# Second pass of a 1x1 convolution block: normalisation moved to VectorE, seed copies to ScalarE, and a new order between the passes

### Which function is being tuned?

```python
def _L0_conv_ref(x, conv, gamma, beta):
    idx = jnp.arange(IN_C)[None, :] + S * jnp.arange(OUT_C)[:, None]
    kernel = conv[:, 0, 0][idx]
    out = jnp.einsum('bchw,oc->bohw', x, kernel)
    mean = jnp.mean(out, axis=(0, 2, 3), keepdims=True)
    var = jnp.var(out, axis=(0, 2, 3), keepdims=True)
    out = (out - mean) * jax.lax.rsqrt(var + EPS)
    out = out * gamma[None, :, None, None] + beta[None, :, None, None]
    return jax.nn.relu(out)
...
x = x + _L0_conv_ref(_gn(x), L0_conv_conv, L0_conv_gamma, L0_conv_beta)
```

### Which lines change?

In the second pass VectorE normalises all four tiles of a chunk (before, VectorE did two and ScalarE two), and ScalarE makes both seed copies of a chunk (before, VectorE). Two semaphores for the normalised halves become one, and VectorE's normalisation now also waits for GpSimd's low part of the chunk before the last. Between the passes the order changes: VectorE starts its share of the quadratic form before it prepares chunk 1, prepares chunk 2 only after the coefficients, and first finishes both spilled chunks of one trip (l = 5, 6), whose store is now issued ahead of that of the first formed chunks. The ends of ScalarE's and VectorE's streams are adapted.

```diff
...
     assert CT == 4 and FORMED[:2] == [0, 1] and len(RELU_AT) == NF
     TRIP_OF = {l: trip for trip, ls in enumerate(TRIPS) for l in ls}
+    TRIP_SPILLS = [SPILLED.index(l) for l in TRIPS[1] if l in SPILLED]
     RESULTS = [(len(TRIPS) - 1, -1)] + [(trip, 0) for trip in range(len(TRIPS) - 1)]
...
             def pair2(j, first=False, last=False):
-                for q in range(len(TRIPS)):
-                    if first and q == 0:
-                        continue
+                order = [2, 1, *range(3, len(TRIPS))] if first else list(range(len(TRIPS)))
+                for i, q in enumerate(order):
                     store_out(j, q)
...
                         if l in SPILLED and not last:
                             load_y(j + 1, SPILLED.index(l))
-                    if q >= TRIP_LAG and not (first and q == TRIP_LAG):
-                        k, offset = RESULTS[q - TRIP_LAG]
+                    if i >= TRIP_LAG:
+                        k, offset = RESULTS[order[i - TRIP_LAG]]
                         if not (last and offset == 0):
                             reload_x(j + offset + 1, k)
-                    if q < TRIP_LAG and not first:
-                        k, offset = RESULTS[q - TRIP_LAG + len(TRIPS)]
+                    elif not first:
+                        k, offset = RESULTS[i - TRIP_LAG + len(TRIPS)]
                         reload_x(j + offset, k)
...
                     dve.wait_ge(hi_turned[i], 16 * B)
                     dve.wait_ge(lo_turned[i], 16 * B)
-                normalise_low2(0, 0, True)
+                normalise2(0, 0, True)
                 dve.wait_ge(sum_lo_ready, DIRECTS * B)
...
                 for ot in range(CT):
+                    if ot == 1:
+                        prepare_next(0, 0, True, False)
                     dve.wait_ge(v_done, ot + 1)
...
-            def normalise_low2(j, r, first):
+            def normalise2(j, r, first):
...
                 if not (first and r < 2):
                     dve.wait_ge(lo2_ready, NF * j + r - 1)
+                    dve.wait_ge(lo3_ready, NF * j + r - 1)
                 dve.wait_ge(coef2_ready, 2 * j + h + 1)
                 dve.wait_ge(*x_arrival(j, l))
-                for ct in range(CH):
+                for ct in range(CT):
                     last = v.tensor_scalar(g2[:, (NF * j + r) % 2, ct, :], xbuf[:, h, ct, cols(k)], coef[:, h, 0, ct:ct + 1],
                                            coef[:, h, 1, ct:ct + 1], ALU.mult, ALU.add)
-                last.then_inc(g2_low_ready, 1)
+                last.then_inc(g2_ready, 1)
...
                 n = NF * j + r
-                dve.wait_ge(g2_low_ready, n + 1)
-                dve.wait_ge(g2_high_ready, n + 1)
+                dve.wait_ge(g2_ready, n + 1)
                 if not (first and r < 2):
...
                 v.tensor_tensor(split[:, (NF * j + r) % SPLITS, 1, 0:CH], g2[:, (NF * j + r) % 2, 0:CH],
                                 split[:, (NF * j + r) % SPLITS, 0, 0:CH], ALU.subtract).then_inc(lo2_ready, 1)
-
-            def seed2(j, r, row, early):
-
-                if not early:
-                    dve.wait_ge(added, CH * (NF * j + r - 2) + row + 1)
-                dve.wait_ge(both2_done, CH * (NF * j + r) + row + 1)
-                v.tensor_copy(bank2(NF * j + r, 2 * row + 1)[:, 0:N], bank2(NF * j + r, 2 * row)[:, 0:N]).then_inc(seeded2, 1)
...
                 if not (last and r == NF - 1):
-                    normalise_low2(j + (r + 1) // NF, (r + 1) % NF, first and r + 1 < NF)
+                    normalise2(j + (r + 1) // NF, (r + 1) % NF, first and r + 1 < NF)
                     sum_x2(j + (r + 1) // NF, (r + 1) % NF, first and r + 1 < NF)
...
                         continue
                     r = FORMED.index(l)
-                    before, r_before = j + (r - 1) // NF, (r - 1) % NF
                     before2, r_before2 = j + (r - 2) // NF, (r - 2) % NF
                     if not (first and r < 2):
-                        seed2(before, r_before, 0, first and r < 3)
+                        add_formed(before2, r_before2, 0)
                     if not (first and r < 2):
-                        add_formed(before2, r_before2, 0)
-                    if not (first and r == 1):
                         prepare_next(j, r, first, last)
-                    if not (first and r < 1):
-                        seed2(before, r_before, 1, first and r < 3)
                     if not (first and r < 2):
                         add_formed(before2, r_before2, 1)
-                    if r + 1 in ADD_AT and not (first and r < 2):
+                    if r + 1 in ADD_AT and not (first and ADD_AT[r + 1] in TRIP_SPILLS):
                         add_spilled(j, ADD_AT[r + 1], 0)
-                    if r in ADD_AT:
-                        if first and r == 2:
-                            add_spilled(j, ADD_AT[r], 0)
+                    if r in ADD_AT and not (first and ADD_AT[r] in TRIP_SPILLS):
                         add_spilled(j, ADD_AT[r], 1)
                     if first and r == 0:
+                        quadratic_form()
+                        batch_coefficients()
+                        for spill in TRIP_SPILLS:
+                            for half in range(2):
+                                add_spilled(j, spill, half)
                         prepare_next(j, 1, first, last)
-                        quadratic_form()
-                        seed2(j, 0, 0, first)
-                        batch_coefficients()
...
             for j in range(1, PAIRS):
                 pair2(j, last=j == PAIRS - 1)
-            seed2(j, NF - 1, 0, False)
-            add_formed(j, NF - 2, 0)
-            seed2(j, NF - 1, 1, False)
-            add_formed(j, NF - 2, 1)
-            for row in range(CH):
-                add_formed(j, NF - 1, row)
+            for r in range(NF - 2, NF):
+                for row in range(CH):
+                    add_formed(j, r, row)
...
                     act.wait_ge(hi_turned[i], 16 * B)
                     act.wait_ge(lo_turned[i], 16 * B)
-                normalise_high2(0, 0, True)
+                coefficients_for(0, 0)
...
                 a.copy(coef[:, h, 0:2], coef_all[:, image]).then_inc(coef2_ready, 1)
-            def normalise_high2(j, r, first):
-                l, n = FORMED[r], NF * j + r
-                h, k = l // NCH, l % NCH
-                if r == 0 or FORMED[r - 1] // NCH != h:
-                    fetch_coefficients(2 * j + h, h)
-                    act.wait_ge(coef2_ready, 2 * j + h + 1)
-                if not (first and r < 2):
-                    act.wait_ge(lo3_ready, n - 1)
-                act.wait_ge(*x_arrival(j, l))
-                for ct in range(CH, CT):
-                    last = a.activation(g2[:, (NF * j + r) % 2, ct, :], xbuf[:, h, ct, cols(k)], ACT.Identity,
-                                        bias=coef[:, h, 1, ct:ct + 1], scale=coef[:, h, 0, ct:ct + 1])
-                last.then_inc(g2_high_ready, 1)
+            def coefficients_for(j, r):
+                l = FORMED[r]
+                if r == 0 or FORMED[r - 1] // NCH != l // NCH:
+                    fetch_coefficients(2 * j + l // NCH, l // NCH)
+
+            def seed2(j, r, row, early):
+
+                if not early:
+                    act.wait_ge(added, CH * (NF * j + r - 2) + row + 1)
+                act.wait_ge(both2_done, CH * (NF * j + r) + row + 1)
+                a.copy(bank2(NF * j + r, 2 * row + 1)[:, 0:N], bank2(NF * j + r, 2 * row)[:, 0:N]).then_inc(seeded2, 1)
...
             def make_hi2(j, r):
-                act.wait_ge(g2_low_ready, NF * j + r + 1)
-                act.wait_ge(g2_high_ready, NF * j + r + 1)
+                act.wait_ge(g2_ready, NF * j + r + 1)
                 a.copy(split[:, (NF * j + r) % SPLITS, 0, 0:CT], g2[:, (NF * j + r) % 2]).then_inc(hi2_ready, 1)
...
                                  scale=bn_a[:, ot:ot + 1]).then_inc(relu_ready, 1)
-            def relu_spilled(j, r):
+            def relu_spilled(j, r, spills):
                 for spill, ot in RELU_AT[r]:
+                    if spill not in spills:
+                        continue
                     if ot == 0:
...
             def pair2(j, first=False, last=False):
                 for r in range(NF):
+                    before, r_before = j + (r - 1) // NF, (r - 1) % NF
                     before2, r_before2 = j + (r - 2) // NF, (r - 2) % NF
...
                         act.wait_ge(bvar_ready, 1)
                         a.activation(b_std[:, :], b_var[:, :], ACT.Sqrt).then_inc(bstd_ready, 1)
+                        seed2(j, 0, 0, first)
+                        act.wait_ge(bn_ready, 1)
+                        seed2(j, 0, 1, first)
+                        for r0 in range(NF):
+                            relu_spilled(j, r0, TRIP_SPILLS)
+                        relu(before2, r_before2, 0)
+                    if not (first and r < 2):
```

(25 more changed lines are left out.)

### What did one profiled run look like?

The page is one execution under the profiler, slowest core; times in us unless marked ns, Lnnn a source line. Parts: engine busy times, 40 slices in busy tenths (PEclk is TensorE's granted clock), DMA queues, the critical chain, the costliest instruction groups (busy, mean ns, idle before and its releaser), DMA issues.

```text
span 2689.4 us, 41045 instructions
## 1 busy us (share of the span) xinstructions
PE 2520.8 (94%) x13892; PEld 1356.8 (50%) x13892; DVE 2414.3 (90%) x3895; ACT 2218.9 (83%) x2722; POOL 1626.4 (60%) x740
## 2 busy tenths in 40 slices
PE   1999999999999999999998989999999999999998
PEld 0555555555555555555554444444444444444444
DVE  7898988989898888989857999999999999999998
ACT  4777777787777778777774999999999999999998
POOL 2666666666666666666662555555555555555554
PEclk9999999999999999999999999999999999999999
DMA  8999999999999999999993899999999999999997
GB/s 281 262 281 278 278 283 279 276 281 276 278 279 286 276 277 278 276 279 278 284 270 111 337 378 386 387 376 385 380 388 390 374 388 388 377 380 379 382 386 296
DMA packets 706255, 853.94 MB, mean 318 GB/s; under 512 B 472800, under 2 KB 562016, under 8 KB 706144
## 3 DMA queue, kind: packets, MB, share of 16 engines
q1 hardware_dynamic: 706144, 852.55, 97.9%
HBM read 470.81 MB, written 264.24 MB: 273 GB/s over the span
## 4 chain that ended last, share of the span: by engine, by line
PE 52%; ACT 22%; DVE 9%; DMA 8%; issue 5%; POOL 2%; SPq 1%; DVEq 0%; ACTq 0%
PE ps_all L1054 26%; PE ps_all L1040 9%; PE ps_all L1042 9%; PE ps_all L1041 9%; DMA xbuf<-x 8%; ACT ps_all L956 7%; ACT arena L930 5%; ACT arena L949 4%; DVE arena L683 3%; ACT arena L944 2%; DVE arena L667 2%; ACT y_sb L965 2%; POOL arena L818 2%; DVE arena L678 2%; ACT arena L965 2%
## 5 line engine op out<-in xcount | busy, mean ns | idle before, releaser
L1040 PE MATMUL ps_all<-arena,d_hi 128*128 128x448 f16 x2048 | 730.7, 357 | 94.8 <-DVE ps_all L691 94.8
L1054 PE MATMUL ps_all<-arena 128*128 128x256 f16 (+2 forms) x4480 | 761.0, 321 | 0.7 <-DMA arena<-arena 0.7
L778 POOL TENSOR_TENSOR arena<-xbuf,arena 128x896 f16<-128x896 f32 x224 | 534.7, 2399 | 341.5 <-ACT arena L857 207.9
L1041 PE MATMUL ps_all<-arena,d_hi 128*128 128x448 f16 x2048 | 729.6, 356 | 0.0
L1042 PE MATMUL ps_all<-arena,d_lo 128*128 128x448 f16 x2048 | 729.1, 356 | 0.0
L818 POOL TENSOR_TENSOR arena<-arena 128x896 f16<-128x896 f32 x160 | 302.3, 1890 | 518.4 <-DVE arena L683 518.4
L1054 PEld LDWEIGHTS ps_all<-arena 128*128 128x128 f16 x4480 | 437.9, 98 | 322.9 <-issue 2.4
L842 ACT ACTIVATE xbuf<-xbuf,coef 128x448 f32<-128x448 f32 (+1 forms) x640 | 529.8, 900 | 0.0
L424 DVE BATCH_NORM_STATS2 x_stats<-xbuf 128x6 f32<-128x448 f32 x896 | 488.1, 608 | 9.6 <-DMA xbuf<-x 9.5
L815 POOL TENSOR_TENSOR arena<-arena 128x896 f16<-128x896 f32 x160 | 402.6, 2516 | 43.7 <-ACT arena L944 39.8
L956 ACT ACTIVATE ps_all<-ps_all,bn_b,bn_a 128x448 f32<-128x448 f32 x640 | 420.4, 696 | 8.2 <-PE ps_all L1042 5.3
(11 more groups left out here) (94 smaller groups left out, 2805.9 us busy)
## 6 DMA issues: line engine op xcount, KB each, us to landing
xbuf<-x SPq DMA_DIRECT2D x154, 1792.0 KB, 13.1
out<-xbuf SPq DMA_DIRECT2D x95, 1792.0 KB, 8.9
xbuf<-x SPq DMA_DIRECT2D x140, 896.0 KB, 6.4
y_scratch<-y_sb SPq DMA_DIRECT2D x64, 896.0 KB, 5.9
y_sb<-y_scratch SPq DMA_DIRECT2D x32, 896.0 KB, 10.6
arena<-y_scratch SPq DMA_DIRECT2D x32, 896.0 KB, 12.1
out<-xbuf SPq DMA_DIRECT2D x32, 896.0 KB, 12.0
arena<-arena SPq DMA_TRANSPOSE x128, 9.7
```

The source lines that it names most:

```text
L778: last = p.tensor_tensor(at[:, 1, ct:ct + step], xbuf[:, h, ct:ct + step, unit_cols(u)], at[:, 0, ct:ct + step], ALU.subtract)
L1040: t.matmul(ps, w[0][:, tile], hi, start=(c == 0 and not add), stop=False, skip_group_check=add)
L1041: t.matmul(ps, w[0][:, tile], lo, start=False, stop=False, skip_group_check=add)
L1054: return t.matmul(out, left, right, start=start, stop=False, skip_group_check=True)
```

### How long did it take before?

| | before |
|---|---|
| median of 3 runs | 2694.59 us (2693.2 to 2694.86) |
| the profiled execution's own time | 2691.21 us, span 2689.4 us |
| busy over the span: TensorE, VectorE, ScalarE, GpSimd | 94%, 90%, 83%, 60% |
| granted TensorE clock over the span | 0.988 of full |
| DMA over the span | 853.94 MB, mean 318 GB/s |
| ReLU of one PSUM bank on ScalarE (L956), mean of 640 | 696 ns |

### What was predicted before the run?

The prediction took the DMA as the bound of the second pass. It counted 5 us from the engines and 5 us from the earlier queue between the passes, 10 us less in sum: 2685 us, range 2665 to 2706 us.

### What happened to the run time?

New time over old: 1.0284, so slower.

| | before | after |
|---|---|---|
| median | 2694.65 us (2693.2 to 2694.86, 4 runs) | 2769.83 us (2767.74 to 2772.23, 4 runs) |
| ratio | | 1.0284, 95% interval 1.0272 to 1.0297 |
| span of the profiled execution | 2689.4 us | 2767.5 us |
| busy: VectorE, ScalarE, GpSimd | 90%, 83%, 60% | 92%, 79%, 59% |
| granted TensorE clock | 0.988 | 0.995 |

A forecast was written before the change was run, and what follows sets the result against it.

The forecast's parts named there:

- VectorE loses two copies of 0.62 us and gains two normalisations of 0.54, which gives back 0.17 us per chunk.: Second pass: 0.17 us per chunk back on VectorE, 0.13 or more on ScalarE, up to 27 us, counted as 5.
- The DMA is the bound; faster engines would only wait longer for x.: Second pass: DMA engines busy 99% at 382 GB/s, traffic unchanged; only about a fifth of the engines' gain counts.
- The store of spilled chunks starts near 1467 us, the coefficients 4 us earlier; worth 5 us.: Between the passes: the queue starts 13 us earlier, 5 counted, since the store of chunks 0 and 1 stays near 1480 us.
- The way to a slower kernel is VectorE's access beside GpSimd, about 2717 us.: Second pass: one normalisation in twenty takes 2.08 us beside GpSimd, costing 22 us; chance of slower by over 0.2%: 0.20.

### Why was the prediction wrong?

The prediction expected 10 us less (2685 us); the kernel took 75 us more (2769.83 us).

**The main cause.** VectorE and GpSimd take turns at SBUF, and the chain of these turns sets the pace of the second pass. In each chunk GpSimd makes two subtractions. The first starts when VectorE's low part is done (in the changed kernel GpSimd waited for it for 415 of 900 us). VectorE's spilled add waits for the first subtraction, the second subtraction waits for that add, and the normalisations wait for the second subtraction; then VectorE makes the sum and the next low part, and the ring is closed. The change put two more normalisations of 0.44 us each (four took 1.77 us undisturbed) at the place where nothing hides them: after GpSimd's second subtraction the normalisations ran on for 0.68 us before and for 1.51 us after the change, and a chunk with a spilled add that waited for nothing else grew from 7.47 to 8.31 us. The seed copies that VectorE gave away are not in this chain. They touch only PSUM, and had run while GpSimd held its turn. With GpSimd's two subtractions cut to 32 of 448 columns, and VectorE's program untouched, the changed kernel took 2667.39 us instead of 2769.83. With the copies put back on VectorE beside the four normalisations it took 2770.07 us, no more than without them.

Over all chunks the loss is smaller than 0.84 us: 75 us over 160 chunks are 0.47 us each. The mean of the chunks with a spilled add went from 7.85 to 8.32 us, that of the others from 7.10 to 7.46 us (1700 to 2600 us). Before the change part of the time went in waits that the slower chain then covered. From 1700 to 2600 us VectorE's idle time for x before the normalisations fell from 22.3 to 2.8 us, and its idle time before the adds from PSUM from 17.3 to 5.0 us.

The Trainium skill states such turns under "SBUF — State Buffer", section "Who interferes with whom": a VectorE instruction with two SBUF inputs contends with a GpSimd instruction that reads SBUF, a one-source normalisation in its two-port mode contends as well, and, of that mode, "Whoever issues first gets the shared pair for the whole instruction; the other **fully blocks**". The traces agree: the add with two SBUF inputs took 1996 ns beside GpSimd and 1082 ns without, the add with one input in PSUM took 1082 and 1087 ns, and the normalisation 680 and 507 ns. The sum and the low part also have two SBUF inputs, but ran while GpSimd was idle, so no run here shows what they would wait.

**"VectorE loses two copies of 0.62 us and gains two normalisations of 0.54, which gives back 0.17 us per chunk."** This is the step that failed. It added lengths as if they were of one kind. The 1.24 us of copies were worth nothing (2770.07 us with them against 2769.83 without), and the normalisations cost nearly their full length, 0.83 us more after GpSimd's second subtraction. The sign of the term was wrong: not 0.17 us back, but 0.47 us lost per chunk on average, and 0.84 us in a chunk with a spilled add that waited for nothing else. With the division of work of before and the new order kept, the kernel took 2689.26 us, so the division of work alone cost about 81 us.

**"The DMA is the bound; faster engines would only wait longer for x."** It was right that the DMA stood close. When GpSimd's work was cut, the changed kernel ran into it: share 1.01 at 393 GB/s, 25 us below the kernel before. But it was one of several limits near 7.5 us per chunk, with ScalarE and the exchange of turns, and less contention did gain a little: with GpSimd's subtractions cut in the same way the kernel before fell by 11 us, to 2681.93 us. A limit like that only caps gains. Any engine chain that grows past it sets the pace: after the change the DMA share was 0.94 and VectorE's 99%.

**"The store of spilled chunks starts near 1467 us, the coefficients 4 us earlier; worth 5 us."** The direction was right, the sizes were not met exactly. The store left at 1462.55 us, the coefficients came 7.5 us earlier (1455.41 against 1462.95 us), and with the new order alone the kernel took 2689.26 us, 3 us less than before (ratio 0.9985, 0.9975 to 0.9994).

**"The way to a slower kernel is VectorE's access beside GpSimd, about 2717 us."** The mechanism was the right one, and its size was 75 us where 22 us were given. The prediction took it for a rare collision (one normalisation in twenty) on top of a sum. It is the rule in every chunk, since VectorE hardly rests and GpSimd works for 4.6 us of each 8.3, and each turn comes at the same place of the chunk. The profile before already showed it in a row that the prediction did not use: the spilled add took 1469 ns and the add of the same shape from PSUM 1079.

What of the cause is not isolated: cutting GpSimd's columns also brings its results sooner, and the change made VectorE's normalisation wait for one of them, GpSimd's low part of the chunk before the last. Two rows speak against this as the reason. The spilled add waits for nothing from GpSimd and still fell from 1996 to 1082 ns, and in the changed kernel the idle time before the normalisations was 3.0 of 900 us, and 2.8 of it were waits for x. No run changed the order of VectorE's instructions in a chunk, so how much of the chain hangs on that order stays open.

### What carries over to other kernels?

Before moving work onto VectorE beside a busy GpSimd, sort its instructions by where their inputs lie, and follow the chain of turns: which VectorE instruction with SBUF inputs waits for which GpSimd instruction, and what GpSimd waits for in return. The length of that chain per iteration is a bound of its own. Work on PSUM that fits beside GpSimd's turns was free under it: 1.24 us of copies per chunk changed nothing here. Compare the mean of an instruction with that of its like: two rows of one shape with different means are a wait that is counted as busy, and "busy 99%" then says neither that the engine is full nor that taking work away will help. A transfer share of 0.99 caps the gain of a change, not its loss: here it left room for 25 us of gain and for 75 us of loss.

### What did the runs show of the hardware?

A wait for the other engine's access appears as length of the instruction and not as idle time: 1082 ns of work were listed as 1996, with 0.0 us idle before them. It goes both ways: GpSimd's second subtraction took 2.74 us where the first, of the same shape, took 1.89 us; cut to 32 columns the two took 0.30 and 0.31 us in a chunk in which VectorE was not in the way.

With GpSimd's subtractions cut in the changed kernel, the core's transfers, reads and writes mixed, ran at 393 GB/s over 200 us, at a DMA share of 1.01. The Trainium skill, "SBUF — State Buffer", section "Summary: rules for kernel authors", advises to reckon with about 358 GB/s for such transfers; where the DMA share was 0.99 or more, this case's windows of 200 us show 380 to 393 GB/s, with one core at work, and the measurement decides.
